# Dummy products on TensorE at three places of an audio tower

## The edit

Five more dummy products stand ahead of the second half's keys. Six are new ahead of the wait for the second half's normalised rows in `moe(1)`, into bank 5. Four are new between the turn of the last rows for the LSTM and its first step, into bank 3. Nothing else changes.

```diff
@@ kvr(g), g = 1
                     e.wait_ge(exp_ready, 2 * g - 1)
-                    keep_warm(5, 0)
+                    keep_warm(10, 0)
@@ moe(g)
                 if g == 0:
                     e.wait_ge(exp_ready, 2 * G - 1)
                     keep_warm(6, 0)
+                else:
+                    keep_warm(6, 5)
                 e.wait_ge(xn2_ready, GT * g + GT)
                 turn_group(g, xt2_turned)
@@ ahead of the LSTM
             turn_group(1, xt3_turned)
             e.wait_ge(expert_used[1], GT * E // 2)
+            keep_warm(4, 3)
             for t in range(T):
```

## The computation

```python
h = tok(x, conv_w, ...)            # conv over 16 frames, std and max pool, projection, layernorm + positions
h = h + attn(layernorm(h), ...)    # RWKV: keys, values, receptance, decayed state over 16 tokens, Wo
h = h + experts(layernorm(h), ...) # 8 dense experts, softmax gates over 0.1
h = h + slstm(layernorm(h), ...)   # two-layer LSTM over 16 steps, projection, gelu, layernorm
h = h + ffn(layernorm(h), ...)     # feed-forward with blockwise FP4 rounding of rows and weights
```

## Where the time went without the edit

| what | value |
|---|---|
| time, median of 3 runs | 522.69 us (522.12 to 523.29) |
| profiled execution: its time, its span | 520.45 us, 518.6 us |
| TensorE (PE) busy | 460.6 us, 89% of the span |
| VectorE (DVE) busy | 407.8 us, 79% |
| GpSimd (POOL) busy | 204.9 us, 40% |
| ScalarE (ACT) busy | 173.7 us, 33% |
| mean granted clock of TensorE | 0.954 |
| chain of waits, by engine | PE 45%, DVE 34%, ACT 6%, POOL 5%, DMA 5%, issue 4% |

### Profiler output for the unedited kernel

The page is one execution under the profiler, slowest core; times in us unless marked ns, Lnnn a source line. Parts: engine busy times, 40 slices in busy tenths (PEclk is TensorE's granted clock), DMA queues, the critical chain, the costliest instruction groups (busy, mean ns, idle before and its releaser), DMA issues.

```text
span 518.6 us, 5640 instructions
## 1 busy us (share of the span) xinstructions
PE 460.6 (89%) x1936; PEld 296.7 (57%) x1936; DVE 407.8 (79%) x750; ACT 173.7 (33%) x368; POOL 204.9 (40%) x198
## 2 busy tenths in 40 slices
PE   4899999999869798995998689999988998889886
PEld 3778888888734355784776223333323334767654
DVE  2479999699858895998768276888888885799983
ACT  0123432232310411244100235565564564422111
POOL 0445555257330372188402333333234321443441
PEclk9999999999998898798689799999999999998989
DMA  8999997660293000001000000000000000000000
GB/s 318 424 420 422 422 420 308 243 244 1 78 444 132 0 3 0 0 1 40 0 2 0 0 0 2 1 1 0 3 0 2 0 2 0 1 0 20 12 20 30
DMA packets 8139, 52.08 MB, mean 100 GB/s; under 512 B 936, under 2 KB 1968, under 8 KB 2992
## 3 DMA queue, kind: packets, MB, share of 16 engines
q1 hardware_dynamic: 8112, 51.74, 24.7%
HBM read 50.69 MB, written 1.05 MB: 100 GB/s over the span
## 4 chain that ended last, share of the span: by engine, by line
PE 45%; DVE 34%; ACT 6%; POOL 5%; DMA 5%; issue 4%; SPq 1%; DVEq 0%; ACTq 0%; POOLq 0%
PE ps L1331 17%; PE ps L1295 12%; PE ps L1394 7%; PE ps L1478 6%; DMA arena<-in_x 5%; DVE bst L841 3%; DVE pooled L1129 2%; DVE pooled L1131 2%; DVE attw L1124 2%; DVE h L1058 2%; POOL rs L390 2%; DVE cst L1133 2%; ACT pooled L699 2%; DVE xn L871 1%; DVE hrow L1139 1%
## 5 line engine op out<-in xcount | busy, mean ns | idle before, releaser
L1331 PE MATMUL ps<-arena 128*128 128x256 f32 x512 | 114.0, 384 | 9.4 <-DMA arena<-in_x 9.3
L1331 PEld LDWEIGHTS ps<-arena 128*128 128x128 f32 x512 | 98.1, 192 | 24.4 <-DMA arena<-in_x 11.0
L398 POOL TENSOR_TENSOR arena<-arena,pooled 128x2048 f32<-128x2048 f32 x16 | 58.9, 3684 | 64.7 <-DVE pooled L928 64.7
L1478 PE MATMUL ps<-arena,h0T 128*64 128x512 f32 x248 | 59.9, 605 | 1.0 <-ACT h0T L704 0.9
L615 ACT ACTIVATE arena<-arena 128x2048 f32<-128x2048 f32 x16 | 30.6, 1911 | 89.2 <-POOL arena L398 89.2
L923 DVE TENSOR_REDUCE pooled<-arena 128x128 f32<-128x2048 f32 x16 | 36.4, 2277 | 19.3 <-DMA arena<-in_xg 19.3
L1394 PE MATMUL ps<-high,x_high_low 128*128 128x512 f32 x128 | 41.5, 443 | 1.4 <-DVE h L1058 1.4
L926 DVE TENSOR_REDUCE pooled<-arena 128x128 f32<-128x2048 f32 x16 | 36.4, 2275 | 4.2 <-PE ps L1295 4.2
L935 DVE TENSOR_REDUCE pooled<-arena 128x128 f32<-128x2048 f32 x16 | 36.3, 2276 | 1.4 <-ACT arena L615 1.4
L1478 PEld LDWEIGHTS ps<-arena,h0T 128*64 128x64 f32 x248 | 16.4, 138 | 32.0 <-issue 23.8
L1559 PE MATMUL ps<-gu_parts,xq_parts 128*128 128x512 f32 (+1 forms) x144 | 33.9, 391 | 0.2 <-DVE arena L1194 0.2
(11 more groups left out here) (178 smaller groups left out, 793.0 us busy)
## 6 DMA issues: line engine op xcount, KB each, us to landing
arena<-in_xg SPq DMA_DIRECT2D x16, 1024.0 KB, 15.6
arena<-in_x SPq DMA_DIRECT2D x15, 1024.0 KB, 13.7
arena<-in_lstm_w SPq DMA_DIRECT2D x1, 4096.0 KB, 22.5
arena<-in_convw SPq DMA_DIRECT2D x3, 1024.0 KB, 17.1
arena<-in_experts SPq DMA_DIRECT2D x1, 2048.0 KB, 9.0
arena<-in_w_gu SPq DMA_DIRECT2D x1, 1408.0 KB, 11.6
params<-in_params SPq DMA_DIRECT2D x1, 1038.0 KB, 26.1
arena<-in_convw SPq DMA_DIRECT2D x2, 512.0 KB, 6.2
```

Of the source, the lines that this page charges most:

```text
L398: pool.tensor_tensor(xg[n % XG], xg[n % XG], bc(mean[:, c % 2, cc * CR + r0:cc * CR + r0 + P].unsqueeze(2), [P, P, BS]), ALU.subtract).the ...
L1331: ins = e.matmul(ps[:, 2 * (c % 2) + o, 0:CR], convw[:, k, cc, o * P:(o + 1) * P], xin[:, k // 4, k % 4, cc], start=(k == 0 and cc == 0), ...
L1478: ins = e.matmul(ps[u * SEQ:(u + 1) * SEQ, bank], src[:, cc], lstm_w[:, w, cc, u], start=(start and cc == 0), stop=(stop and cc == DC - 1))
```

## Expected

The prediction saw TensorE standing at engine handovers, its clock halving some microseconds after going idle. Keys 0, experts 1.1 and LSTM 2.1 sum to 3.2 us off 522.69, giving 519.5 us; range 517.6 to 522.4.

## Measured

The edit hardly moved the run time (-0.47%).

| | before | with the change |
|---|---|---|
| time, median of 20 runs each | 522.27 us | 519.88 us |
| ratio | 1 | 0.9953, 95% interval 0.9936 to 0.9971 |
| profiled execution: its time, its span | 520.45 us, 518.6 us | 519.36 us, 517.4 us |
| mean granted clock of TensorE | 0.954 | 0.966 |
| TensorE busy | 460.6 us | 468.2 us |

The change is 0.47% faster, 2.4 us, with an interval of 1.5 to 3.3 us (the ratio's bounds times 522 us). TensorE is busy for 7.6 us more, with dummies, and the kernel ends earlier all the same.

What follows compares the result with a forecast made beforehand.

Steps and rivals of the forecast that it cites:

- Keys, predicted zero: Second half's keys: ten dummies start them 1.3 us later, but the full clock needs about 10.9 us, not 12.26; sum zero.
- Experts, predicted 1.1 us: Second half's experts: dummies fill TensorE's gap up to 245.15 us; turn and logits come sooner, counted as 1.1 us.
- the experts end about 1.1 us earlier: Second half's experts: turn from 1.98 to 1.10 us, logits some 0.6; more capped by VectorE's gates at 257.8 us.
- 0.6 us was forecast for them: Logits of the second half's experts: they were to give some 0.6 us.
- as was forecast from the first half: Experts: clock falls about 6 us behind six dummies, as in the first half; 24 products, 7.61 us, stay half slow.
- LSTM, predicted 2.1 us: Ahead of the LSTM: 16 products take 3.58 us instead of 5.91; 2.3 less 0.35 and a little on the turn.
- the 0.35 us by which the dummies were to hold up the first state: Ahead of the LSTM: four dummies run from 288.5 to 292.2 us, 0.35 us past the first state's arrival.
- The LSTM is a chain to the end, so this stays: From the LSTM to the kernel's end: the 2.1 us gained there was to be kept in full.

## Review

### Why the prediction was right in its sum and wrong in one term

The prediction was 519.5 us, 3.2 us under before; measured were 519.88 us, 2.4 under (1.5 to 3.3). That the sum came so near is partly luck: 1.1 us that didn't come at the experts stand against 0.4 us more than forecast at the LSTM. The main cause of the gain is the LSTM's place. The four dummies fill TensorE's wait ahead of the first state, the granted clock stays at 1.00 where it was 0.50, and the 16 products on the chain behind it take 3.61 us instead of 5.91. From the last rows of the norm to the second gate sums it takes 9.41 us in all five executions with these dummies and 11.82 to 11.92 us in the three without. With these dummies alone the kernel took 519.73 us against 522.00, a ratio of 0.9965 (0.9951 to 0.9979, clear of 1); with the keys' alone 0.9997 (0.9980 to 1.0014), with the experts' alone 0.9988 (0.9968 to 1.0008), neither of which can be told from no change.

- **Keys, predicted zero: right.** It was argued that ten dummies end 1.3 us too late and that the full clock gives this back. (24 products of 0.447 us make 10.7 us and not the stated 10.9; the sum stays at zero within 0.2 us.) A second execution of the change shows nearly that: the keys start at 178.13 us and take 10.46 us. But there is a firmer reason that the prediction left out. VectorE's quotient, which the output products read, is the floor: TensorE waited 1.67 and 0.85 us for it in two executions of the change. Faster keys can bring the next stage forward only where VectorE waits for them, as in one execution without these dummies, by about 0.9 us.
- **Experts, predicted 1.1 us: wrong.** The step that failed is "the experts end about 1.1 us earlier". The turn did fall from 1.98 to 1.09 us, the logits even from 3.58 to 1.95 (0.6 us was forecast for them), and the clock did fall again, as was forecast from the first half. Missed was that the products behind the logits need the low part of the rows, which GpSimd makes by a subtraction. It comes 5.6 us after the norm's start, with and without the change, since GpSimd makes it only after its own expert sums. TensorE got there early, waited 2.87 us, and did the remaining 20 products in 6.97 us. It began them 5.61 us after the norm's start, only 0.3 us sooner than before (5.93), and from there to the turn of the gates it took 6.81 us, against 5.74 before. The bias came 15.79 and 15.20 us after the norm's start in two executions of the change, against 15.04 before, and 14.87 and 15.63 in two kernels whose code is unchanged there: no gain, within what one execution differs from the next. The dummies moved the low stretch off waits and onto products. Without them it begins at 241 to 244 us and ends at 254.7 to 257.6, with them (the change twice, and this place alone) it begins at 248.6 to 250.5 and ends at 256.5 to 258.8.
- **What the experts' place lacked: shown only in part.** Three more dummies in the wait for GpSimd, or one behind the turn and two in that wait, cut the low stretch from 6.8 and 6.9 us in two executions of the change to 3.4 us, in one trace each. They didn't prevent the fall: it came at 249.7 and 250.0 us, with the change at 250.5 and 249.6. With both places filled the bias came 14.43 us after the norm's start, 0.6 us sooner than before, and VectorE waited for nobody there. VectorE's fourth pair of expert sums behind the bias came 19.78 us after the norm's start, against 23.12 and 22.52 us with the change, but 2.0 us of that are a second low stretch that is missing in this trace, as it once is without such filling. The Trainium skill, "TensorE: Matmul & The Clock Gate", Part 1, says that the clock is low by default and that recent activity of the array releases it. The return of the clock agrees: the low stretch was half as long where dummies filled TensorE's wait. The fall in the trace with both places filled doesn't show it: TensorE was busy for 0.71 to 1.00 of each microsecond from 244 us on, with dummies, turns and eight-column products, and the clock fell at 250.0 us. Whether more dummies there would hold it stays open.
- **LSTM, predicted 2.1 us: right, a little small.** The term that was mis-sized is the 0.35 us by which the dummies were to hold up the first state: they ended at 292.13 us with the state's rows ready at 292.08 (291.79 and 0.29 of VectorE's last product), so that nearly nothing was lost, and the place gives 2.51 us: 2.30 on the 16 products and 0.2 ahead of them.
- **"The LSTM is a chain to the end, so this stays": only in part.** The gain is carried unchanged through the LSTM. In the feed-forward tail behind it the granted clock falls a varying number of times: from the second gate sums to the last residual sum it takes 217.76 to 217.83 us in four executions, one of them with these dummies, 218.74 in the change's profile and 219.5 in three others. That is none of the three executions without these dummies and four of the five with them. With 2.51 at the LSTM and nothing at the other two places the measured 2.4 us (1.5 to 3.3) leaves room for such a loss on average. The count suggests that the change makes these falls likelier; eight executions don't show it, and it stays open.

### What to carry to other kernels

Dummy products pay where the engine's own wait is the last thing ahead of dense work on the critical chain, and where they end when the awaited data come; here that is one place of three. Ask of each gap which engine sets the next stage (at the keys VectorE, at the experts GpSimd), and what the engine does between the dummies and the dense work: here that was turns, a wait and narrow products, the clock fell behind the dummies in all five executions that have them, and in the three without further filling the low stretch landed on the work itself. Compare stretches between two instructions of one engine, not spans, when the effect is smaller than what one execution differs from the next.

### What was not expected of the hardware

The moment at which the clock falls varies from one execution to the next of the same code: in three kernels whose code up to there differs by the keys' dummies at most, the low stretch at the experts began at 241.0, 242.3 and 243.9 us by the windows, while TensorE's last product ahead of it ended at 238.9, 239.8 and 240.1 us. In the feed-forward tail one more low stretch (486 to 490 us) costs about 1.7 us, a loss of the size of the whole gain.
